# First attention of a decoder: the causal mask of the exponentials set by a minimum and a selection instead of a mask product

### Which function is being tuned?

```python
q, k, v = heads(x @ wq.T), heads(x @ wk.T), heads(x @ wv.T)      # 16 x 16 x 128 x 16
q, k = rope(q), rope(k)
attn = jnp.einsum('bhqd,bhkd->bhqk', q, k) / sqrt(16)
attn = jnp.where(causal, attn, -inf)
out = jnp.einsum('bhqk,bhkd->bhqd', softmax(attn), v)
x = layernorm(x + out @ wo.T)
# then cross attention, experts, and the three parts of layer 1
...
```

### What was edited?

The keys-by-queries scores go without a mask product. ScalarE takes exponentials of all of them, and the entries that the mask hides are set to zero behind it, in place: for even groups by VectorE, as the minimum with a table that holds 3e38 or 0; for odd groups by GpSimd, with a selection on the index. The product with the values waits for that instead of for the exponentials, and stands one group later in TensorE's order (the last two of a step in the next step's groups 0 and 1); what hangs on it on VectorE moves by one group as well. GpSimd's split of queries and keys is cut in two, with selections between its pieces.

```diff
@@ constants
-        mask_kq = sb("mask_kq", [P, BANK], BF16)
+        keep = sb("keep", [P, P])
+        clipped = {"v": signal("clipped_v", 4), "g": signal("clipped_g", 4)}
...
@@ TensorE
                     def weigh(w, n):
-                        need(pe, exps, w, n + 1)
+                        need(pe, clipped["vg"[n % 2]], w, n // 2 + 1)
...
                             need(pe, exps, u, n + 1 - 2)
-                            pe.matmul(psum[:, C[n % 2]], identb[:], mask_kq[:], start=True, stop=False,
-                                      skip_group_check=True)
                             for q, at in enumerate(ats):
                                 mm = pe.matmul(psum[:, C[n % 2], q * P:(q + 1) * P],
...
-                                               start=False, stop=True, skip_group_check=True)
+                                               start=True, stop=True, skip_group_check=True)
                         if "D" in stages and n == 0:
                             project_out(d, 0)
+                            weigh(d, 6)
+                        if "D" in stages and n == 1:
                             weigh(d, 7)
...
-                        if "C" in stages and n:
-                            weigh(u, n - 1)
+                        if "C" in stages and n > 1:
+                            weigh(u, n - 2)
...
-                        if "D" in stages and n == 3:
+                        if "D" in stages and n == 4:
                             project_out(d, 1)
@@ VectorE
+                    def clip(w, n):
+                        if w == 0 and n == 0:
+                            dve.wait_ge(early_loaded, EARLY0)
+                        need(dve, exps, w, n + 1)
+                        at = probs[:, n % 4].rearrange("p (h t) -> p h t", t=P)
+                        nc.vector.tensor_tensor(at, at, keep[:].unsqueeze(1).broadcast_to([P, 4, P]), ALU.min).then_inc(clipped["v"].sem, 1)
...
+                        if "C" in stages and n % 2:
+                            clip(u, n - 1)
...
                         if "D" in stages and n == 0:
                             residual(d, 0)
+                        if "D" in stages and n == 1:
                             invert(d, 1, 0)
-                        if "D" in stages and n == 1:
+                        if "D" in stages and n == 2:
                             invert(d, 1, 1)
                             norm(d, 1)
...
-                        if "C" in stages and n == 5:
+                        if "C" in stages and n == 6:
                             invert(u, 0, 0)
...
-                        if "C" in stages and n == 6:
+                        if "C" in stages and n == 7:
                             invert(u, 0, 1)
                             norm(u, 0)
@@ GpSimd
+                    def clip(w, n):
+                        need_alone(pool, exps, w, n + 1)
+                        at = probs[:, n % 4].rearrange("p (h t) -> p h t", t=P)
+                        nc.gpsimd.affine_select(at, at, [[0, 4], [1, P]], ALU.is_ge, 0.0, 0, -1).then_inc(clipped["g"].sem, 1)
...
                     if "S" in stages:
-                        split_qk(u + 2)
+                        split_qk(u + 2, (0, 1))
+                    if "C" in stages:
+                        clip(u, 1)
+                    if "S" in stages:
+                        split_qk(u + 2, (2, 3))
+                    if "C" in stages:
+                        clip(u, 3)
                     if "A" in stages:
                         times_cos(0)
                     if "B" in stages:
                         split_max(b, 0)
+                    if "C" in stages:
+                        clip(u, 5)
                     if "A" in stages:
                         times_cos(1)
...
+                    if "C" in stages:
+                        clip(u, 7)
                     if "B" in stages:
                         split_max(b, 1)
```

More of the change, by code:

```diff
@@ L337, in _ @@
                 load(sp, identb[:], ins["identb"].bitcast(BF16), early_loaded, early_count)
-                load(sp, mask_kq[:], ins["mask_kq"].bitcast(BF16), early_loaded, early_count)
+                load(sp, keep[:], ins["keep"], early_loaded, early_count)
                 for s in range(3):
@@ L553, in step @@
                             cross_step(-3)
-                        if u == NPAIR - 1 and n == 6:
+                        if u == NPAIR - 1 and n == 7:
                             cross_step(-2)
@@ L631, in step @@
                             rotate(0)
-                        if "D" in stages and n == 4:
+                        if "D" in stages and n == 5:
                             for k in range(2):
@@ L683, in split_max, with split_qk @@
                     nc.gpsimd.tensor_tensor(at[2], rest[:, j], at[1], ALU.subtract).then_inc(max_split.sem, 1)
-                def split_qk(s):
-                    need_alone(pool, rotated, s, 2)
-                    need_alone(pool, stacked[(s - 2) % 3], (s - 2) // 3, SLOTS * 16)
+                def split_qk(s, ops):
                     at = [parts[:, s % 2, :, n] for n in range(PARTS)]
                     whole = qk[:, s % 2].rearrange("p (s c) t -> p s (c t)", s=2)
[L690 to L696, removed]
+                    if 0 in ops:
+                        need_alone(pool, rotated, s, 2)
+                        need_alone(pool, stacked[(s - 2) % 3], (s - 2) // 3, SLOTS * 16)
+                        nc.gpsimd.tensor_scalar(at[0], whole, 1.0, 0.0, ALU.mult, ALU.add).then_inc(split.sem, 1)
+                        need_alone(pool, split, s, 1)
+                        nc.gpsimd.tensor_tensor(left, whole, at[0], ALU.subtract).then_inc(split.sem, 1)
+                    if 2 in ops:
+                        need_alone(pool, split, s, 2)
+                        nc.gpsimd.tensor_scalar(at[1], left, 1.0, 0.0, ALU.mult, ALU.add).then_inc(split.sem, 1)
+                        need_alone(pool, split, s, 3)
+                        nc.gpsimd.tensor_tensor(at[2], left, at[1], ALU.subtract).then_inc(split.sem, 1)
                 def step(u, stages):
@@ L2565, in constants @@
         "cos": cos.astype(np.float32), "sin": sin.astype(np.float32),
-        "mask_qk": bf16_bits(np.tile(behind, (1, 4))), "mask_kq": bf16_bits(np.tile(behind.T, (1, 4))),
+        "mask_qk": bf16_bits(np.tile(behind, (1, 4))), "keep": np.where(behind.T < 0, 0, 3e38).astype(np.float32),
         "ident": eye, "identb": bf16_bits(eye), "ones_pad2": pad2,
```

### What does the profiler show before the change?

How to read it: one execution, slowest core, us unless ns; L and a number is a source line. 1 busy time by engine, 2 the same in 40 slices (tenths; PEclk the granted TensorE clock), 3 DMA queues, 4 the chain that set the end, 5 groups by cost and what they waited for, 6 DMA issues and landing times. The chain is left out here.

```text
span 983.4 us, 19154 instructions
## 1 busy us (share of the span) xinstructions
PE 816.0 (83%) x6610; PEld 567.2 (58%) x6611; DVE 614.4 (62%) x1290; ACT 450.9 (46%) x1050; POOL 438.5 (45%) x697
## 2 busy tenths in 40 slices
PE   3499998878888888887388799975898869989996
PEld 2366665543333333332135688864787757878885
DVE  6557677637788888888328211154698885375554
ACT  1133333323777777777442244442876742333221
POOL 4665564144366666644430644537776541000000
PEclk8799999976999999999798899987899988999999
DMA  3953753031232323221096344522221100000000
GB/s 110 221 93 84 200 116 71 4 108 50 72 80 75 96 67 83 78 62 30 7 376 193 108 128 115 116 68 65 76 60 34 33 1 1 1 22 1 22 23 21
DMA packets 80987, 77.91 MB, mean 79 GB/s; under 512 B 8858, under 2 KB 76275, under 8 KB 80195
## 3 DMA queue, kind: packets, MB, share of 16 engines
q1 hardware_dynamic: 77059, 66.28, 24.7%
q0 software_dynamic: 3840, 10.49, 4.3%
HBM read 39.98 MB, written 11.01 MB: 52 GB/s over the span
## 5 line engine op out<-in xcount | busy, mean ns | idle before, releaser
L1158 DVE TENSOR_REDUCE a_neg_max<-psum 128x2 f32<-128x512 f32 x256 | 165.2, 676 | 31.0 <-PE psum L1045 29.3
L1119 ACT ACTIVATE stack<-psum 128x512 f32<-128x512 f32 x256 | 144.4, 594 | 46.3 <-PE psum L1055 45.5
L1923 PE MATMUL psum<-by_token,a_w_parts 128*128 128x512 f32 x432 | 113.1, 411 | 0.0
L1055 PE MATMUL psum<-stack 64*128 64x256 bf16 x512 | 93.3, 279 | 14.3 <-DMA stack<-a_max_rows 13.4
L1045 PE MATMUL psum<-stack 64*128 64x256 bf16 x512 | 89.7, 284 | 17.5 <-DVE a_neg_max L1158 17.1
L1923 PEld LDWEIGHTS psum<-by_token,a_w_parts 128*128 128x128 f32 x432 | 82.9, 193 | 16.3 <-issue 0.2
L1017 PE MATMUL psum<-stack,a_v_pad 128*32 128x256 f32 x1024 | 83.5, 399 | 5.9 <-ACT stack L1119 4.3
L1045 PEld LDWEIGHTS psum<-stack 64*128 64x128 bf16 x512 | 35.0, 96 | 77.6 <-DVE a_neg_max L1158 43.3
L1398 POOL DMA_INDIRECT m_silu_s<-tokens,m_source x48 | 45.7, 953 | 75.9 <-DVE m_source L1690 35.9
L613 DVE TENSOR_REDUCE neg_max<-psum 128x4 f32<-128x512 f32 x64 | 43.6, 685 | 47.2 <-PE psum L479 47.2
L533 ACT ACTIVATE probs<-psum 128x512 f32<-128x512 f32 x64 | 38.6, 603 | 66.2 <-PE psum L458 66.2
(11 more groups left out here) (315 smaller groups left out, 1936.2 us busy)
## 6 DMA issues: line engine op xcount, KB each, us to landing
stack<-parts SPq DMA_DIRECT2D x48, 256.0 KB, 5.1
stack<-parts SPq DMA_DIRECT2D x96, 128.0 KB, 2.6
expert_results<-m_y_tok SPq DMA_DIRECT2D x12, 512.0 KB, 3.0
stack<-mask_scratch SPq DMA_DIRECT2D x32, 128.0 KB, 2.7
m_w<-in_l0m_w SPq DMA_DIRECT2D x1, 4096.0 KB, 24.1
m_w<-in_l0m_w SPq DMA_DIRECT2D x1, 2816.0 KB, 19.1
xt<-in_x_t SPq DMA_DIRECT2D x8, 256.0 KB, 6.0
x_res<-in_x SPq DMA_DIRECT2D x1, 2048.0 KB, 10.7
```

Source lines behind the costliest of these rows:

```text
L1055: mm = pe.matmul(psum[:, C[n % 2], kc * T1:(kc + 1) * T1], head[:, 1, kc * P:(kc + 1) * P], head[:, 0], start=True, stop=True)
L1119: nc.scalar.activation(probs[:, (n ^ 1) % 8], psum[:, C[n % 2]], ACT.Exp).then_inc(exps.sem, 1)
L1158: nc.vector.tensor_reduce(neg_max[:, j, :, n % 2, n % 8 // 2], psum[:, B[(H1 * b + n) % 3]].rearrange("p (c t) -> p c t", t=T1), AX.X, ALU ...
L1923: mm = pe.matmul(psum[:, (GATE, UP)[n][i % 2]].rearrange("p (b t) -> p b t", t=P), w_parts[:, wp, n, kc, t * P:(t + 1) * P], ht_parts[:, 4 ...
```

### How fast was the old version?

| what | value |
|---|---|
| time, median of 3 runs | 990.62 us (987.85 to 994.91) |
| profiled execution: its own time, and its span | 985.19 us, 983.4 us |
| granted TensorE clock, mean | 0.935 |
| TensorE busy | 816.0 us (83%) |
| VectorE busy | 614.4 us (62%) |
| ScalarE busy | 450.9 us (46%) |
| GpSimd busy | 438.5 us (45%) |
| the 64 keys-by-queries mask products | from 48.0 to 208.0 us of the span |

### What was predicted before the run?

TensorE was taken to set the pace in the first attention. Removed mask products gain 10.8 us, a delayed output product costs 2: about 8.5 us net, 990.6 to 982 us, range 973 to 992.

### Did it help?

Slower: a run takes 2.2% more time than it did.

The changed kernel takes 1012.84 us (median of 4 runs, 1007.91 to 1020.28) against 991.08 us (987.85 to 994.91): 1.0224 times the time before, 95% interval 1.0151 to 1.0298. The forecast was 982 us.

What follows compares the result with a forecast made beforehand.

Steps and rivals of the forecast that it cites:

- TensorE's gain: First attention, TensorE: removing mask products at 0.22 us each, seven in seven steps, gives 10.8 us.
- an eighth lost in a longer wait for the row maxima: Each step's eighth mask product gains nothing: the chain to the next maxima does not shorten, so TensorE's stop grows.
- the last step, counted as nothing: The first attention's last step, run among the cross attention's first work, was credited with no gain.
- The net of 10.8 and 2: Whole kernel: TensorE's 10.8 us gain less 2 us of delayed output products, given as about 8.5 us gained.
- the selection: GpSimd, between its splits: four selections per step at 1.2 us fit its idle time and the slack of the maxima.
- the way to a loss: Selections of 2.5 us or more make GpSimd set the pace: about 1001 us; slower by over 1% had chance 0.15.
- has room: VectorE, busy about 15 us of a 21.7 us step, can take four minima per step, 2.8 us.
- The 0.3 us forecast for that last wait: Inversion and normalisation behind the eighth maximum can hold the output product some 0.3 us a step, 2 us in all.
- 0.69 us for a minimum: VectorE, four minima per step: each priced at 0.69 us, like a product of that shape, so 2.8 us.

### Why was the prediction wrong?

**What the change cost, and why.** The time went from 991.1 to 1012.8 us, because VectorE's minima come late and TensorE's product with the values waits for them: 14.8 us of standing still in the trace after the change, none in that of a kernel without masking. The output product, pushed back by the last minimum of a step, waited 9.0 us instead of 2.5. With minima and selections both left out the kernel took 977.3 us; with selections alone 982.4, with minima alone 997.8, with both 1012.8. So of the 35.5 us that the new masking costs, the minima alone make 20.5, the selections alone 5.1, and 9.9 come only from the two together. These differences hold the clock's share as well (below). With a one-input reduction in the minimum's place, selections kept, the kernel took 1003.0 us, 9.8 less than with the minimum, and the wait of the product with the values fell from 14.8 to 9.2 us in its trace; how much of the 9.8 is the second input alone is not shown, as the clock differed.

**Right in size, in part by luck: TensorE's gain.** The mask product was counted at 0.22 us, seven to a step, 10.8 us in all, with an eighth lost in a longer wait for the row maxima. The kernel without masking gained 13.3 us, and the wait for the maxima grew from 1.45 to 1.66 us, as said. In the traces the seven steps before the last shortened by 10.4 us (143.5 to 133.1), but a full step by 1.22 (21.70 to 20.48) where 1.54 was counted: TensorE's busy time fell by 1.48 us for eight products, 0.19 each. Two later steps gained 1.7 and 1.9 us instead, and there a stop of 0.6 us for exponentials, which the sum did not count, is gone too; the last step, counted as nothing, gained 1.8. (The net of 10.8 and 2 is 8.8 us, not 8.5; the forecast stays at 982.)

**Right: the selection.** It was allowed 1.2 us, and over 2.5 us was named as the way to a loss. It takes 0.64 us undisturbed, and with selections alone a step at the full clock takes 20.45 us, against 20.48 with none. The loss came by another way.

**Wrong: "has room".** VectorE's 2.8 us for four minima were set against 15 busy us in a step of 21.7. That is a mean. What counts is the stretch ahead of TensorE's wait: in groups 1 and 2 of a step stand two reductions, two reciprocals, a normalisation, a shuffle and a sine product without a gap, and behind them the second minimum, which TensorE needs one group later. Even where it ran its plain 0.68 us, with the selections left out, TensorE waited 0.80 us for it, and 0.43 us for the normalised output, which the fourth minimum pushes back. The 0.3 us forecast for that last wait was put down to the shifted order and rested on no row; with the order shifted and no minima, no full step has it.

**Wrong: 0.69 us for a minimum.** It was priced by one undisturbed product of the same shape. The 32 minima took 1.06 us in the mean and up to 1.75, because an operation of VectorE with two inputs in SBUF waits for an operation of GpSimd under way. The selections move GpSimd's cosine products back, onto the second minimum and onto the rotation ahead of the third (the rotation is VectorE's sum of its own sine product and GpSimd's cosine product). A minimum of 1.75 us and a rotation of 1.77 us both ended 0.55 us after such a cosine product. The trace before had the sign of it. On VectorE:

```profile
141.87 1.66 DVE L590 TENSOR_TENSOR qk_swap<-qk_swap,sin 128x512 f32<-128x512 f32 x1
```

and on GpSimd:

```profile
140.85 2.13 POOL L696 TENSOR_TENSOR parts<-qk_cos,parts 128x1024 bf16<-128x1024 f32 x1 [0.18 <-POOL parts L694]
143.16 1.50 POOL L705 TENSOR_TENSOR qk_cos<-qk,cos 128x512 f32<-128x512 f32 x1 [0.18 <-POOL parts L696]
```

The same sine product that takes 0.69 us elsewhere took 1.66 and ended 0.55 us after GpSimd's split. The other sine products and all rotations of the first attention before the change, from its first scores on, were not held so: they took 0.62 to 0.72 us. The Trainium skill has this as a rule (SBUF — State Buffer, "Who interferes with whom"): "A DVE instruction with two SBUF inputs contends with a GpSimd instruction that reads SBUF". The traces agree: 1.75 us with two inputs, 0.67 with one, in the same place. No term of the prediction stood for this wait.

**Left out: the clock.** With minima alone, two successive steps with the same waits took 23.36 us at a granted clock of 0.93 and 21.72 at 1.00. In the first the clock fell to 1.2 GHz just after TensorE had stood for 1.66 us and, one product later, for 0.43. Before the change all full steps ran at 1.00; after it, the last four stretches of the first attention show 0.87, 0.84, 0.92 and 0.76. Lost share times duration gives 0.14 x 26.4 = 3.7 us before and 0.13 x 26.42 + 0.16 x 21.76 + 0.08 x 20.35 + 0.24 x 30.74 = 15.9 us after, so the clock took at most 12 of the 21 us by which the two traces of the first attention differ; at most, since part of it hides behind the waits. The new waits are not shown to be what lowered it: with selections alone TensorE had no new wait, and three early steps still ran at 0.91 and 0.92. They took 18.69, 22.13 and 21.88 us where the kernel without masking took 17.12, 20.51 and 20.48 at 1.00, 4.6 us more, while a full step at 1.00 was no longer than without masking. So the 5.1 us of selections alone look like clock and not like a queue, and with minima alone, too, seven of the eight stretches ran below the full clock (0.81 to 0.93), so part of the 20.5 us is clock. What lets the same waits lower the clock in one step and not in the next stays open.

### What carries over to other kernels?

Price work for VectorE by where it stands: look in the timeline for a gap ahead of the place where another engine will wait for it, not at the busy share. An operation with two inputs in SBUF is to be priced with GpSimd's work of that moment; compare the mean with the median of the same operation, and look whether the long ones end half a microsecond after a GpSimd row. Moving GpSimd's work in time can undo a schedule in which the two engines mostly missed each other: TensorE's wait for the second minimum was 0.80 us without the selections and 1.91 with them. And compare steps at the same granted clock before putting a difference down to a wait: a step with the same waits took 23.36 us at 0.93 and 21.72 at 1.00.

### What did the runs show of the hardware?

- The block of VectorE by GpSimd goes both ways: GpSimd's cosine product of 1.27 us took 1.70 when it began during a sine product of VectorE. A selection blocks as well: a minimum begun at 114.28, during a selection from 114.07 to 114.71, took 0.97 us.
- Reductions of exponentials (one tile read from SBUF, 0.63 to 0.69 us), shuffles (one tile read, 0.70 to 0.74) and the normalised output (one input in PSUM, one in SBUF, 0.42) were not stretched. But one operation that reads a single tile was: the pair of normalisations that scale a tile by a mean and a factor per row, from SBUF to SBUF, took 1.57 us beside GpSimd's split of queries and keys, 0.73 without. So the number of tiles read does not settle it for every operation.
- A selection of 128x512 in float32 takes GpSimd 0.64 us, half of a product of two tiles of that shape (1.27).
